# A cross-attention stage with key and value products of 64 rows side by side, and its first two key tiles as plain fp32 products

## The chip, the cores and the metric

The kernel runs on the 8 cores of one Trainium2 chip. Each core computes 4 of the 32 batch entries with the same program; the cores exchange nothing. The metric is the device time of the slowest core, in microseconds (us).

## The reference, cut to what matters

One layer of a perceiver: cross-attention (stage A), self-attention with a relative bias (stage B), and a quantised feed-forward (stage C), each with a residual and a layer norm ahead of it. The change lies in stage A, where keys and values come from the context (256 tokens of 192 features for each batch entry) through a weight with a low-rank addition:

```
def _lora(t, down, up, alpha):
    return t @ down @ up * (LORA_W * alpha[0] / RANK)
q_in = x @ Wq + _lora(x, q_down, q_up, q_alpha)
org_ctx, ipa_ctx = context[:, :end, :], context[:, end:, :]      # end = 252
k_in = org_ctx @ Wk + _lora(org_ctx, k_down, k_up, k_alpha)
v_in = org_ctx @ Wv + _lora(org_ctx, v_down, v_up, v_alpha)
out = _attention(q_in, k_in, v_in) + _attention(q_in, ipa_ctx @ Wk_ipa, ipa_ctx @ Wv_ipa)
return out @ Wo + bo + _lora(out, o_down, o_up, o_alpha)
```

There are 16 heads of 64 and 64 query tokens per entry. `_attention` is softmax(q k / 8) v.

## The kernel before, in words

Every engine has its own program, written out by hand, and the engines meet in semaphores (`S[name]`); an engine runs its list strictly in order. A core's 4 entries are two tiles t of two entries (128 query rows). Heads are taken in 8 pairs, a pair filling 128 columns, so stage A is 16 steps i (tile t = i // 8, pair h = i % 8), run by the loop at lines 1466 to 1515 on TensorE (PE).

**Products of keys and values.** `merge` (VectorE, DVE, line 761) adds the low-rank product to the weight in place; `lora_product` (PE, line 1083) makes it. An fp32 number is then cut into a high part in float32r (a copy by ScalarE, ACT: `weight_high`, line 489; of the context by DVE: `ctx_high`, line 751) and a low part, the rest (DVE `keys_low`, `values_low`; GpSimd, POOL, `values_low` for the second half, and `split_ctx`). The 192 features are 128 rows and a rest of 64; the host lays the rest out twice, in partitions 0 to 63 and again in 64 to 127 (`by_rows`, line 1570). `keys(i)` (line 1145) makes one pair's keys of a tile's 512 tokens, and `values(j)` (line 1161) the values of 128 tokens for 4 pairs. Each is five float32r products over 128 rows and 512 columns: high by high, high by low and low by high of the first 128 features, then two for the rest, where `ctx_re` holds the high parts in its lower partitions and the low ones in its upper. `keys` writes `k_bank`, `values` writes `v_bank`, one bank of PSUM each, so the next `keys` waits for `key_copy` (ACT, line 507) and the next `values` for `value_copy` (ACT, line 512).

**A step.** In step i PE does: `scores` for two pairs (odd i), `keys(i + 3)`, `pv(i - 1)` (probabilities by values, line 1207), `values(i + 4)`, `transposes(i)` (of the probabilities, line 1194). Between these, at given steps, stand others: `queries(1)` (i = 2), the low-rank products of the output weight (i = 2, 4), the transposes of the quantised feed-forward weights (i = 5, 7, 8), `a_project` (i = 9, 14), and the first parts of stage B (i from 11). ACT copies keys, takes the exponentials (`exps`), copies values and transposed probabilities. DVE takes maxima, normalises, copies outputs (`head_outputs`) and quantises the feed-forward weights.

**The start.** PE keeps busy on zeros until the low-rank products of the key weight can run; after `merge("k", 1)` come `first_transposes` (of the normalised input), `lora_product` for q and v, `keys(0)`, `keys(1)`, `queries(0)`, `keys(2)`, `keys(3)`, `image_products(0)` and `values(0)`, `image_keys(0)` (both for the 4 image tokens), more low-rank products, `scores(0)`, `values(1)` to `values(3)`. DVE has `xnT_copy` (of the transposed input) ahead of the merges of q and v. `lora_product("k", 3)` takes the bank of the image tokens and so waits for `image_keys_copy(0)` on ACT.

**Stage B's middle.** `skew` (SyncE, SP, line 304) writes the relative scores to DRAM and reads them back slanted, for each tile; for the second tile its reads wait for the additions of `logits(0, 1)` on DVE; POOL then masks them (`causal`), and `logits(1, 0)` waits for that.

PE runs a matmul as a tile of the array given by its rows and columns. Where two matmuls stand on different rows (or columns) of the array, and write different banks or partitions, the trace shows them starting together.

Of the kernel before, what the change touches and what calls it, by code (L numbers as in the profile page):

```python
# [18 lines left out]
F32 = mybir.dt.float32  # L19
# [7 lines left out]
P = 128  # L27
# [19 lines left out]
G = 4  # L47
# [3 lines left out]
CK, CP = 2, CD // 2  # L51
CR = CD - P
HK = HID // P
# [25 lines left out]
def wait(eng, sem, value):  # L79

    if value >= 1:
        eng.wait_ge(sem, value)


def build(nc, d, out):
    ctx = ExitStack()
    with ctx:
        def sb(name, shape, dt=F32, scope=ctx):
            return scope.enter_context(nc.sbuf_tensor(name, shape, dt))
# [50 lines left out]
        a_wq = sb("a_wq", [P, DK, ID])  # L140
        wk_hi, wk_lo = (sb(f"wk_{n}", [P, 2, ID], F32R) for n in ("hi", "lo"))
        a_wo = sb("a_wo", [P, PAIRS, D])
        wv_lo = sb("wv_lo", [P, 2, ID], F32R)
        with ExitStack() as scope:
# [4 lines left out]
        with ExitStack() as scope:  # L149
            ctx_hi = [sb(f"ctx_hi{i}", [P, TB * CTX], F32R, scope) for i in range(TILES)]  # L150
            ctx_lo = [sb(f"ctx_lo{i}", [P, TB * CTX], F32R, scope) for i in range(TILES)]
            ctx_re = [sb(f"ctx_re{i}", [P, TB * CTX], F32R, scope) for i in range(TILES)]
            kT = [sb(f"kT{i}", [P, TB, CTX], F32, scope) for i in range(RING)]
            v = [sb(f"v{i}", [P, KEY_TILES, G * P], F32, scope) for i in range(2)]
        with ExitStack() as scope:
# [8 lines left out]
            yo = [sb(f"yo{i}", [P, D], F32, scope) for i in range(TILES)]  # L164
        sb("a_space", [P, (3 * TILES * TB * CTX + RING * TB * CTX + 2 * KEY_TILES * G * P)])

# [105 lines left out]
        def _(sp):  # L272
# [75 lines left out]
            sp.wait_ge(S["wk_split"], 4)  # L348
            sp.wait_ge(S["wv_split"], 3)
            sp.wait_ge(S["lora_full"], nth("q", 3))  # L350
# [36 lines left out]
        def _(pool):  # L387
# [7 lines left out]
            def split_ctx(t):  # L395

                low = slice(CR, P)
                pool.wait_ge(S["ctx_hi_ready"], 2 * t + 2)
                pool.tensor_tensor(ctx_lo[t][:], ctx_raw[:, 0, :], ctx_hi[t][:].bitcast(F32), ALU.subtract).then_inc(S["ctx_lo_ready"], 1)

                pool.wait_ge(S["ctx_lo_ready"], t + 1)
                pool.tensor_tensor(ctx_re[t][low], ctx_raw[low, 1, :], ctx_re[t][low].bitcast(F32), ALU.subtract).then_inc(S["ctx_split"], 1)
                pool.wait_ge(S["ctx_split"], t + 1)

            def values_low():

                cols = slice(HALF, 2 * HALF)
                pool.wait_ge(S["wv_hi_ready"], 4)
                pool.wait_ge(S["wv_split"], 2)
                pool.tensor_tensor(wv_lo[:, :, cols], a_wv[:, :, cols], wv_hi[:, :, cols].bitcast(F32), ALU.subtract).then_inc(S["wv_split"], 1)  # L410

# [76 lines left out]
        def _(act):  # L488
# [18 lines left out]
            def key_copy(i):  # L507
                act.wait_ge(S["k_full"], i + 1)
                act.activation(kT[i % RING][:, :, 0:ORG], k_bank[:].rearrange("p (b j) -> p b j", b=TB)[:, :, 0:ORG],  # L509
                               ACT.Copy).then_inc(S["k_done"], 1)  # L510

            def value_copy(j):

                m = P if j % 2 == 0 else P - IPA
                act.wait_ge(S["v_full"], j + 1)
                act.activation(v[j // G % 2][0:m, j % G, :], v_bank[0:m, :], ACT.Copy).then_inc(S["v_done"], 1)  # L516

# [106 lines left out]
            for i in range(STEPS):  # L624
# [63 lines left out]
        def _(dve):  # L688
# [62 lines left out]
            def ctx_high(t):  # L751

                dve.wait_ge(S["ctx_in"], 16 * (t + 1))
                dve.tensor_copy(ctx_hi[t][:], ctx_raw[:, 0, :]).then_inc(S["ctx_hi_ready"], 1)
                dve.tensor_copy(ctx_re[t][:], ctx_raw[:, 1, :]).then_inc(S["ctx_hi_ready"], 1)

# [17 lines left out]
            def keys_low(h):  # L774

                cols = slice(h * HALF, (h + 1) * HALF)
                for k in range(2):
                    dve.wait_ge(S["wk_hi_ready"], 2 * h + k + 1)
                    dve.tensor_tensor(wk_lo[:, k, cols], a_wk[:, k, cols], wk_hi[:, k, cols].bitcast(F32), ALU.subtract).then_inc(S["wk_split"], 1)

            def values_low():

                for k in range(2):
                    dve.wait_ge(S["wv_hi_ready"], k + 1)
                    dve.tensor_tensor(wv_lo[:, k, 0:HALF], a_wv[:, k, 0:HALF], wv_hi[:, k, 0:HALF].bitcast(F32), ALU.subtract).then_inc(S["wv_split"], 1)

# [289 lines left out]
        def _(pe):  # L1076
# [68 lines left out]
            def keys(i):  # L1145
                t, h, n, p = group(i)
                if i == 0 or i == G:

                    pe.wait_ge(S["wk_split"], 2 * n + 2)
                if h == 0:  # L1150
                    pe.wait_ge(S["ctx_split"], t + 1)

                wait(pe, S["k_done"], i)
                cols = slice(h * P, (h + 1) * P)
                parts = ((wk_hi[:, 0, cols], ctx_hi[t]), (wk_hi[:, 0, cols], ctx_lo[t]), (wk_lo[:, 0, cols], ctx_hi[t]),
                         (wk_hi[:, 1, cols], ctx_re[t]), (wk_lo[:, 1, cols], ctx_re[t]))
                for k, (w, c) in enumerate(parts):
                    m = pe.matmul(k_bank[:], w, c[:], start=(k == 0), stop=(k == len(parts) - 1))  # L1158
                m.then_inc(S["k_full"], 1)

            def values(j):
                n, tile = j // G, j % G
                t = n // GROUPS
                if j == 0 or j == G:

                    pe.wait_ge(S["wv_split"], n + 2)
                    pe.wait_ge(S["lora_merged"], nth("k", 1))
                pe.wait_ge(S["ctx_split"], t + 1)

                wait(pe, S["v_done"], j)  # L1170
                at, cols = slice(tile * P, (tile + 1) * P), half_of(n)
                parts = ((ctx_hi[t], wv_hi[:, 0, cols]), (ctx_hi[t], wv_lo[:, 0, cols]), (ctx_lo[t], wv_hi[:, 0, cols]),
                         (ctx_re[t], wv_hi[:, 1, cols]), (ctx_re[t], wv_lo[:, 1, cols]))
                for k, (c, w) in enumerate(parts):
                    m = pe.matmul(v_bank[:], c[:, at], w, start=(k == 0), stop=(k == len(parts) - 1))  # L1175
                m.then_inc(S["v_full"], 1)
# [281 lines left out]
            lora_product("k", 3)  # L1458
# [7 lines left out]
            for i in range(STEPS):  # L1466
# [161 lines left out]
```

## Time and profile before

| | |
|---|---|
| two runs shown | 180.36 and 181.67 us, median 181.02 us |
| the profiled execution | 176.45 us |
| its span, slowest core (6) | 174.7 us; the cores have 172.0 to 174.7 |
| granted PE clock, mean of core 6 | 0.987 |
| PE busy (matmuls) | 159.1 us, 91% of the span |
| DVE, ACT, POOL busy | 108.5, 76.8, 30.9 us |
| DMA, share of 16 engines | 35.4% on the queue that SP fills |

How to read it: the span runs from the first to the last instruction of a core; 1.75 us of the execution's 176.45 lie outside it. Matmuls are pipelined, so the start of one and the start of the next say more than the duration of one. An fp32 matmul stands in the trace as two records, a float32r one as a single record. All float32r rows are written `f32`.

### The profile page before, as it was taken

The numbers are of one execution on the slowest core, as the hardware profiler recorded it, in microseconds if no ns is written. First come the engines' busy times: TensorE is split into PE (matmuls) and PEld (weight loads), VectorE is DVE, ScalarE is ACT, GpSimd is POOL, SyncE is SP. The second block draws the span as 40 slices with busy tenths as digits, with TensorE's granted clock in tenths as the row PEclk, the third lists the DMA queues.
The fourth block names the chain that finished last, engine by engine and source line by source line (L and its number), as shares of the span: only waits on it lengthen the run. The fifth ranks groups of instructions, "written<-read, shape, count | busy, mean of one in ns | idle before, by whom it ended". The sixth has DMA issues, their size and how long they took to land.

```text
span 174.7 us, 4387 instructions; the slowest of 8 cores (172.0 to 174.7 us)
## 1 busy us (share of the span) xinstructions
PE 159.1 (91%) x1768; PEld 110.5 (63%) x1768; DVE 108.5 (62%) x312; ACT 76.8 (44%) x186; POOL 30.9 (18%) x46
## 2 busy tenths in 40 slices
PE   5998898799999999999999999999998959998763
PEld 1336644347867688686887779786688825873331
DVE  0877208593749799996284355604279359457992
ACT  2022445817357566586336653521233325226421
POOL 3050004100704042251000000001400040001560
PEclk9999999999999999999999999999999987999998
DMA  4799999987000000008940060036013400000001
GB/s 121 249 280 234 280 273 247 293 269 273 2 0 0 8 0 0 4 0 339 294 164 1 26 216 5 0 134 114 0 76 102 75 4 2 0 6 0 0 2 60
DMA packets 14603, 18.12 MB, mean 104 GB/s; under 512 B 5579, under 2 KB 9939, under 8 KB 14582
## 3 DMA queue, kind: packets, MB, share of 16 engines
q1 hardware_dynamic: 14582, 17.84, 35.4%
q8 instruction: 14, 0.23, 0.6%
q14 instruction: 7, 0.06, 0.1%
HBM read 16.45 MB, written 1.32 MB: 102 GB/s over the span
## 4 chain that ended last, share of the span: by engine, by line
PE 71%; DVE 11%; ACT 7%; DMA 4%; issue 3%; SPq 1%; POOL 0%; DVEq 0%
PE bank L1158 11%; PE bank L1175 11%; PE bank L1229 9%; PE bank L1306 7%; PE bank L1335 5%; PE bank L1222 5%; PE bank L1191 5%; PE bank L1142 4%; DMA a_wk<-in_Wk 4%; PE bank L1204 4%; PE bank L1116 2%; DVE hs L957 2%; DVE c_u L833 2%; PE bank L1097 2%; ACT pr L532 2%
## 5 line engine op out<-in xcount | busy, mean ns | idle before, releaser
L509 ACT ACTIVATE kT<-bank 128x504 f32<-128x504 f32 x16 | 9.4, 590 | 20.5 <-PE bank L1158 20.3
L1389 PE MATMUL bank<-fcrow,ones 128*128 128x512 bf16 x48 | 13.2, 430 | 2.0 <-POOL fcrow L462 2.0
L532 ACT ACTIVATE pr<-bank,negmax 128x252 f32<-128x252 f32 x32 | 14.6, 465 | 0.0
L516 ACT ACTIVATE v<-bank 128x512 f32<-128x512 f32 (+1 forms) x16 | 9.6, 599 | 8.7 <-PE bank L1175 8.7
L813 DVE COPY oT<-bank 128x128 f32<-128x128 f32 x16 | 4.6, 286 | 12.6 <-PE bank L1222 12.6
L1222 PEld LDWEIGHTS bank<-pT,v 128*64 128x64 f32 x256 | 8.8, 137 | 5.1 <-issue 3.5
L807 DVE TENSOR_SCALAR pr<-pr,rinv 128x252 f32<-128x252 f32 x32 | 11.1, 388 | 0.6
L426 POOL TENSOR_TENSOR w_q<-w_raw,w_unit 128x1024 bf16<-128x1024 f32 x4 | 7.7, 1917 | 20.9 <-DVE w_raw L857 20.9
L442 POOL TENSOR_TENSOR rstd<-var,minus_half 128x1 f32<-128x1 f32 x3 | 1.7, 553 | 54.7 <-DVE var L703 44.0
L1222 PE MATMUL bank<-pT,v 128*64 128x64 f32 x256 | 10.9, 228 | 0.0
L792 DVE TENSOR_REDUCE negmax<-bank 128x2 f32<-128x504 f32 x16 | 10.7, 671 | 0.0
L1389 PEld LDWEIGHTS bank<-fcrow,ones 128*128 128x128 bf16 x48 | 5.0, 107 | 9.1 <-issue 3.5
L538 ACT ACTIVATE pT<-bank 128x512 f32<-128x512 f32 x16 | 9.5, 596 | 1.1 <-PE bank L1204 1.1
L1204 PE MATMUL bank<-ident,pr 128*128 128x128 f32 x64 | 9.9, 277 | 0.0
L1175 PE MATMUL bank<-wv_hi,ctx_hi 128*128 128x512 f32 x16 | 8.0, 498 | 1.7 <-ACT v L516 1.7
L1191 PE MATMUL bank<-kT,qT 64*64 64x256 f32 x128 | 8.8, 388 | 0.6 <-ACT pr L532 0.6
L1335 PE MATMUL bank<-b_wv,bxnT 128*128 128x512 f32 x16 | 9.3, 723 | 0.0
L1158 PE MATMUL bank<-ctx_hi,wk_hi 128*128 128x512 f32 x16 | 7.9, 495 | 1.4 <-ACT kT L509 1.4
L1204 PEld LDWEIGHTS bank<-ident,pr 128*128 128x128 f32 x64 | 7.6, 141 | 2.1 <-issue 0.3
L1229 PE MATMUL bank<-a_wo,oT 128*128 128x256 f32 x32 | 8.1, 392 | 0.4 <-DVE oT L813 0.4
L1306 PEld LDWEIGHTS bank<-bxnT,b_wq 128*64 128x64 f32 x256 | 7.8, 138 | 1.1 <-issue 1.1
L420 POOL COPY kT<-kipa 128x8 f32<-128x8 f32 x16 | 2.8, 202 | 31.8 <-ACT kipa L505 26.8
(163 smaller groups left out, 362.5 us busy)
## 6 DMA issues: line engine op xcount, KB each, us to landing
w_ipa<-in_W_ipa SPq DMA_DIRECT2D x4, 384.0 KB, 12.5
ctx_raw<-in_ctxT SPq DMA_DIRECT2D x2, 512.0 KB, 10.1
a_wk<-in_Wk SPq DMA_DIRECT2D x2, 512.0 KB, 9.8
a_wq<-in_Wq SPq DMA_DIRECT2D x2, 512.0 KB, 10.4
a_wv<-in_Wv SPq DMA_DIRECT2D x2, 512.0 KB, 10.0
a_wo<-in_Wo SPq DMA_DIRECT2D x1, 1024.0 KB, 9.5
w_raw<-in_w_fc SPq DMA_DIRECT2D x1, 1024.0 KB, 5.7
w_raw<-in_w_proj SPq DMA_DIRECT2D x1, 1024.0 KB, 8.7
```

The lines of the kernel that those rows point to most:

```text
L532: m = act.activation(pr[q][:, b, 0:ORG], s_view[q][:, b, 0:ORG], ACT.Exp, bias=negmax[q][:, 0, b:b + 1], accum_out=sums[q][:, 0, b:b + 1])
L792: dve.tensor_reduce(negmax[q][:, 0, :], s_view[q][:, :, 0:ORG], AX.X, ALU.max, negate=True)
L807: dve.tensor_scalar(pr[q][:, b, 0:ORG], pr[q][:, b, 0:ORG], rinv[q][:, 0, b:b + 1], None, ALU.mult)
L1158: m = pe.matmul(k_bank[:], w, c[:], start=(k == 0), stop=(k == len(parts) - 1))
L1175: m = pe.matmul(v_bank[:], c[:, at], w, start=(k == 0), stop=(k == len(parts) - 1))
L1191: m = pe.matmul(s_view[hh][b * T:(b + 1) * T, p, :], q[head, b, :], key[head, b, :], start=True, stop=True)
L1204: m = pe.transpose(pt_bank[:, n * P:(n + 1) * P], pr[i % 2][:, b, j * P:(j + 1) * P], ident[:])
L1222: m = pe.matmul(pv_bank[k * DH:(k + 1) * DH, b * T:(b + 1) * T], v[n % 2][:, 2 * b + j, col:col + DH], pT[i % 2][:, 2 * k + j, b * T:(b + ...
L1229: m = pe.matmul(dst[:, 0:D], o[:, k].rearrange("p b n -> p (b n)"), w[:, k, :], start=(k == 0), stop=(k == PAIRS - 1))
L1306: m = pe.matmul(dst[b * T:(b + 1) * T, n * T:(n + 1) * T], w[:, k, col:col + DH], bxnT[t][:, k, b * T:(b + 1) * T], start=(k == 0), stop=( ...
L1335: m = pe.matmul(b_v_bank[t][h][:], bxnT[t][:, k, :], b_wv[:, k, h * 512:(h + 1) * 512], start=(k == 0), stop=(k == DK - 1))
L1389: pe.matmul(spare[:], ones[:], fcrow[:, 0:512], start=True, stop=True)
```

## The change: what it does

The rest's two products are cut differently. Before, both were 128 rows high: (high, low) of the context by the high weight twice, then by the low weight twice. Now the high weight of the rest holds its high part in one half of the partitions and its low part in the other, so one product of 128 rows over the context's high part gives high by high and low by high, and one product of 64 rows is left, high weight by low context. For `keys` that one lies in the lower 64 partitions and is its last product; for `values` it lies in the upper 64 and is its first. `values(i + G)` moves from behind `pv(i - 1)` to right behind `keys(i + 3)`, and at the start `values(0)` to right behind `keys(3)`. The context's rest now has a high and a low tile of all 128 partitions.

Keys of tiles 0 and 1 become plain fp32 products of the merged weight and the raw context (`first_keys`), in `k_bank` and `v_bank`, ahead of `first_transposes`; their last products, of 64 rows, lie in the two halves of the array. ACT copies them, and the third, before the value weights' high halves. Since values of a later group now come ahead of `pv`, `value_copy` and `image_values` get a wait for it. `load_ctx(1)` waits for the first keys. On ACT one `weight_copy` of step 8 moves behind `exps`, and in stage B `b_queries(1, 1)` moves ahead of `b_transposes(0, 0)`.

```diff
 # SP
+                if n >= 2:
+                    sp.wait_ge(S["pv_full"], G * (n - 1))          # image_values(n)
...
             sp.wait_ge(S["ctx_split"], 1)
+            sp.wait_ge(S["k_full"], 2)
             load_ctx(1)
 # POOL
-                pool.tensor_tensor(ctx_re[t][low], ctx_raw[low, 1, :], ctx_re[t][low].bitcast(F32), ALU.subtract).then_inc(S["ctx_split"], 1)
+                pool.tensor_tensor(rest_lo[t][:], ctx_raw[:, 1, :], rest_hi[t][:].bitcast(F32), ALU.subtract).then_inc(S["ctx_split"], 1)
...
-                pool.tensor_tensor(wv_lo[:, :, cols], a_wv[:, :, cols], wv_hi[:, :, cols].bitcast(F32), ALU.subtract).then_inc(S["wv_split"], 1)
+                pool.tensor_tensor(wv_lo[:, cols], a_wv[:, 0, cols], wv_hi[:, 0, cols].bitcast(F32), ALU.subtract).then_inc(S["wv_split"], 1)
+                pool.tensor_tensor(wv_hi[LOW, 1, cols], a_wv[LOW, 1, cols], wv_hi[LOW, 1, cols].bitcast(F32), ALU.subtract).then_inc(S["wv_split"], 1)
 # ACT
             key_copy(0)
             key_copy(1)
+            key_copy(2)
             weight_high("v", 0, wv_hi, a_wv, "wv_hi_ready")
             query_copy(0)
-            key_copy(2)
             key_copy(3)
+            value_copy(0)
             image_copy(0)
-            value_copy(0)
...
                 if i == 8:
                     weight_copy(2)
-                    weight_copy(3)
...
                     exps(i + 1)
+                if i == 8:
+                    weight_copy(3)
 # DVE, keys_low (values_low alike, with LOW)
+                dve.wait_ge(S["wk_hi_ready"], 2 * h + 1)
+                dve.tensor_tensor(wk_lo[:, cols], a_wk[:, 0, cols], wk_hi[:, 0, cols].bitcast(F32), ALU.subtract).then_inc(S["wk_split"], 1)
+                dve.wait_ge(S["wk_hi_ready"], 2 * h + 2)
+                dve.tensor_tensor(wk_hi[HIGH, 1, cols], a_wk[HIGH, 1, cols], wk_hi[HIGH, 1, cols].bitcast(F32), ALU.subtract).then_inc(S["wk_split"], 1)
 # PE, keys(i)
-                         (wk_hi[:, 1, cols], ctx_re[t]), (wk_lo[:, 1, cols], ctx_re[t]))
+                         (wk_hi[:, 1, cols], rest_hi[t][:]), (wk_hi[LOW, 1, cols], rest_lo[t][LOW]))
...
+            def first_keys():
+                pe.wait_ge(S["lora_merged"], nth("k", 1))
+                pe.wait_ge(S["ctx_in"], 16)
+                for i, dst in enumerate((k_bank, v_bank)):
+                    pe.matmul(dst[:], a_wk[:, 0, i * P:(i + 1) * P], ctx_raw[:, 0, :], start=True, stop=False)
+                for i, (dst, rows) in enumerate(((k_bank, LOW), (v_bank, HIGH))):
+                    pe.matmul(dst[:], a_wk[rows, 1, i * P:(i + 1) * P], ctx_raw[rows, 1, :], start=False, stop=True).then_inc(S["k_full"], 1)
 # PE, values(j)
-                parts = ((ctx_hi[t], wv_hi[:, 0, cols]), (ctx_hi[t], wv_lo[:, 0, cols]), (ctx_lo[t], wv_hi[:, 0, cols]),
-                         (ctx_re[t], wv_hi[:, 1, cols]), (ctx_re[t], wv_lo[:, 1, cols]))
+                parts = ((rest_lo[t][HIGH, at], wv_hi[HIGH, 1, cols]), (rest_hi[t][:, at], wv_hi[:, 1, cols]),
+                         (ctx_hi[t][:, at], wv_hi[:, 0, cols]), (ctx_hi[t][:, at], wv_lo[:, cols]), (ctx_lo[t][:, at], wv_hi[:, 0, cols]))
 # PE, order at the start
-            pe.wait_ge(S["lora_merged"], nth("k", 1))
+            first_keys()
             first_transposes()
...
-            keys(0)
-            keys(1)
+            keys(2)
             queries(0)
-            keys(2)
             keys(3)
+            values(0)
             image_products(0)
-            values(0)
-            image_keys(0)
             lora_product("v", 2)
             lora_product("v", 3)
+            image_keys(0)
 # PE, order in step i
                 if 0 < i < STEPS - 3:
                     keys(i + 3)
+                if i + G < STEPS:
+                    values(i + G)
...
                 if i:
                     pv(i - 1)
...
-                if i + G < STEPS:
-                    values(i + G)
 # PE, stage B
+            b_queries(1, 1)
             b_transposes(0, 0)
-            b_queries(1, 1)
             b_keys(1, 1)
```

## Rows read from the trace of the kernel before

**Rows 1.** The page, part 4: chain of waits, shares of the span by engine.
```profile
PE 71%; DVE 11%; ACT 7%; DMA 4%; issue 3%; SPq 1%; POOL 0%; DVEq 0%
```
**Rows 2.** Stretch of core 6: us, then engine busy (instructions), clock, DMA.
```profile
36.00:80.00 44.00, 44.00 (x402) 31.86 (x399) 35.24 (x103) 26.65 (x71) 11.79 (x16) 1.00 0.17 57
```
**Rows 3.** Chain of waits at the start: start us, us, what (records).
```profile
11.58 0.66 PE bank L1105 x4
12.23 1.07 PE bank L1097 x8
13.30 1.37 PE bank L1158 x5
14.69 0.60 ACT kT L509
...
15.34 1.42 PE bank L1158 x5
16.76 1.78 PE bank L1142 x16
...
21.81 1.84 PE bank L1116 x8
...
26.98 1.02 PE bank L1191 x16
```
**Rows 4.** Timeline of PE, values at the start; idle before and releaser in brackets.
```profile
30.14 0.47 PE L1175 MATMUL bank<-wv_hi,ctx_hi 128*128 128x512 f32 x1 [0.78 <-ACT v L516]
...
34.85 0.47 PE L1175 MATMUL bank<-wv_hi,ctx_hi 128*128 128x512 f32 x1 [0.90 <-ACT v L516]
```
**Rows 5.** Timeline of PE, waits in steps 9 and 13.
```profile
80.55 1.09 PE L1191 MATMUL bank<-kT,qT 64*64 64x256 f32 x16 [0.37 <-ACT pr L532]
...
102.78 1.09 PE L1191 MATMUL bank<-kT,qT 64*64 64x256 f32 x16 [0.24 <-ACT pr L532]
```
**Rows 6.** Timeline of POOL, stage B: mask of the second tile's relative scores.
```profile
139.34 2.35 POOL L434 TENSOR_SCALAR_AFFINE_SELECT ex<-ex 64x1024 f32<-64x1024 f32 x2 [14.96 <-DMA ex<-z_scratch]
```
**Rows 7.** Timeline of PE, one step: start, us, line, rows*columns of the tile, count.
```profile
51.23 0.50 PE L1158 MATMUL bank<-ctx_hi,wk_hi 128*128 128x512 f32 x1
51.57 0.40 PE L1158 MATMUL bank<-ctx_lo,wk_hi 128*128 128x512 f32 x1
...
52.27 0.40 PE L1158 MATMUL bank<-ctx_re,wk_lo 128*128 128x512 f32 x1
52.60 0.69 PE L1222 MATMUL bank<-pT,v 128*64 128x64 f32 x16
53.21 0.50 PE L1175 MATMUL bank<-wv_hi,ctx_hi 128*128 128x512 f32 x1
...
54.25 0.40 PE L1175 MATMUL bank<-wv_lo,ctx_re 128*128 128x512 f32 x1
54.49 0.60 PE L1204 MATMUL bank<-ident,pr 128*128 128x128 f32 x4
```
**Rows 8.** Chain of waits, stage B: two fp32 products of values.
```profile
123.52 1.72 PE bank L1335 x4
```
**Rows 9.** Timeline of PE around products of 32 rows in step 4.
```profile
57.82 0.40 PE L1175 MATMUL bank<-wv_lo,ctx_re 128*128 128x512 f32 x1
58.14 1.14 PE L1095 MATMUL bank<-factors_o 32*128 32x256 f32 x8
59.21 0.66 PE L1204 MATMUL bank<-ident,pr 128*128 128x128 f32 x4
```
**Rows 10.** Timeline of PE around products of 64 rows in stage B.
```profile
108.89 1.14 PE L1295 MATMUL bank<-b_nd,rT 64*128 64x256 f32 x8
109.95 0.69 PE L1222 MATMUL bank<-pT,v 128*64 128x64 f32 x16
```
**Rows 11.** Timeline of DVE and ACT at the start: merges of q; image keys' copy.
```profile
13.60 1.39 DVE L772 SCALAR_TENSOR_TENSOR a_wq<-bank,alpha,a_wq 128x512 f32<-128x512 f32 x2
...
25.53 0.22 ACT L505 ACTIVATE kipa<-bank 128x64 f32<-128x64 f32 x1
```

More of the change, by code:

```diff
@@ L51 @@
 CK, CP = 2, CD // 2
-CR = CD - P
+LOW, HIGH = slice(0, P // 2), slice(P // 2, P)
 HK = HID // P
@@ L140, in build @@
         a_wq = sb("a_wq", [P, DK, ID])
-        wk_hi, wk_lo = (sb(f"wk_{n}", [P, 2, ID], F32R) for n in ("hi", "lo"))
+        wk_hi, wk_lo = sb("wk_hi", [P, 2, ID], F32R), sb("wk_lo", [P, ID], F32R)
         a_wo = sb("a_wo", [P, PAIRS, D])
-        wv_lo = sb("wv_lo", [P, 2, ID], F32R)
+        wv_lo = sb("wv_lo", [P, ID], F32R)
         with ExitStack() as scope:
@@ L151, in build @@
             ctx_lo = [sb(f"ctx_lo{i}", [P, TB * CTX], F32R, scope) for i in range(TILES)]
-            ctx_re = [sb(f"ctx_re{i}", [P, TB * CTX], F32R, scope) for i in range(TILES)]
+            rest_hi = [sb(f"rest_hi{i}", [P, TB * CTX], F32R, scope) for i in range(TILES)]
+            rest_lo = [sb(f"rest_lo{i}", [P, TB * CTX], F32R, scope) for i in range(TILES)]
             kT = [sb(f"kT{i}", [P, TB, CTX], F32, scope) for i in range(RING)]
@@ L348, in _ @@
             sp.wait_ge(S["wk_split"], 4)
-            sp.wait_ge(S["wv_split"], 3)
+            sp.wait_ge(S["wv_split"], 4)
             sp.wait_ge(S["lora_full"], nth("q", 3))
@@ L395, in split_ctx @@
             def split_ctx(t):
-                low = slice(CR, P)
                 pool.wait_ge(S["ctx_hi_ready"], 2 * t + 2)
@@ L515, in value_copy @@
                 act.wait_ge(S["v_full"], j + 1)
+                if j % G == 0 and j // G >= 2:
+                    act.wait_ge(S["pv_full"], j - G)
                 act.activation(v[j // G % 2][0:m, j % G, :], v_bank[0:m, :], ACT.Copy).then_inc(S["v_done"], 1)
@@ L776, in keys_low @@
                 cols = slice(h * HALF, (h + 1) * HALF)
-                for k in range(2):
-                    dve.wait_ge(S["wk_hi_ready"], 2 * h + k + 1)
-                    dve.tensor_tensor(wk_lo[:, k, cols], a_wk[:, k, cols], wk_hi[:, k, cols].bitcast(F32), ALU.subtract).then_inc(S["wk_split"], 1)
+                dve.wait_ge(S["wk_hi_ready"], 2 * h + 1)
+                dve.tensor_tensor(wk_lo[:, cols], a_wk[:, 0, cols], wk_hi[:, 0, cols].bitcast(F32), ALU.subtract).then_inc(S["wk_split"], 1)
+                dve.wait_ge(S["wk_hi_ready"], 2 * h + 2)
+                dve.tensor_tensor(wk_hi[HIGH, 1, cols], a_wk[HIGH, 1, cols], wk_hi[HIGH, 1, cols].bitcast(F32), ALU.subtract).then_inc(S["wk_split"], 1)
             def values_low():
-                for k in range(2):
-                    dve.wait_ge(S["wv_hi_ready"], k + 1)
-                    dve.tensor_tensor(wv_lo[:, k, 0:HALF], a_wv[:, k, 0:HALF], wv_hi[:, k, 0:HALF].bitcast(F32), ALU.subtract).then_inc(S["wv_split"], 1)
+                cols = slice(0, HALF)
+                dve.wait_ge(S["wv_hi_ready"], 1)
+                dve.tensor_tensor(wv_lo[:, cols], a_wv[:, 0, cols], wv_hi[:, 0, cols].bitcast(F32), ALU.subtract).then_inc(S["wv_split"], 1)
+                dve.wait_ge(S["wv_hi_ready"], 2)
+                dve.tensor_tensor(wv_hi[LOW, 1, cols], a_wv[LOW, 1, cols], wv_hi[LOW, 1, cols].bitcast(F32), ALU.subtract).then_inc(S["wv_split"], 1)
             def maxima(i):
@@ L1146, in keys @@
                 t, h, n, p = group(i)
-                if i == 0 or i == G:
+                if i == 2 or i == G:
                     pe.wait_ge(S["wk_split"], 2 * n + 2)
+                    pe.wait_ge(S["ctx_split"], 1)
                 if h == 0:
                     pe.wait_ge(S["ctx_split"], t + 1)
-                wait(pe, S["k_done"], i)
+                wait(pe, S["k_done"], i if i > 2 else 1)
                 cols = slice(h * P, (h + 1) * P)
-                parts = ((wk_hi[:, 0, cols], ctx_hi[t]), (wk_hi[:, 0, cols], ctx_lo[t]), (wk_lo[:, 0, cols], ctx_hi[t]),
-                         (wk_hi[:, 1, cols], ctx_re[t]), (wk_lo[:, 1, cols], ctx_re[t]))
+                parts = ((wk_hi[:, 0, cols], ctx_hi[t][:]), (wk_hi[:, 0, cols], ctx_lo[t][:]), (wk_lo[:, cols], ctx_hi[t][:]),
+                         (wk_hi[:, 1, cols], rest_hi[t][:]), (wk_hi[LOW, 1, cols], rest_lo[t][LOW]))
                 for k, (w, c) in enumerate(parts):
-                    m = pe.matmul(k_bank[:], w, c[:], start=(k == 0), stop=(k == len(parts) - 1))
+                    m = pe.matmul(k_bank[:], w, c, start=(k == 0), stop=(k == len(parts) - 1))
                 m.then_inc(S["k_full"], 1)
+            def first_keys():
[5 more added lines that the diff above has]
+                    pe.matmul(dst[:], a_wk[rows, 1, i * P:(i + 1) * P], ctx_raw[rows, 1, :], start=False, stop=True).then_inc(S["k_full"], 1)
             def values(j):
@@ L1164, in values @@
                 if j == 0 or j == G:
-                    pe.wait_ge(S["wv_split"], n + 2)
+                    pe.wait_ge(S["wv_split"], 2 * n + 2)
                     pe.wait_ge(S["lora_merged"], nth("k", 1))
                 pe.wait_ge(S["ctx_split"], t + 1)
+                if j == 0:
+                    pe.wait_ge(S["k_done"], 2)
                 wait(pe, S["v_done"], j)
                 at, cols = slice(tile * P, (tile + 1) * P), half_of(n)
-                parts = ((ctx_hi[t], wv_hi[:, 0, cols]), (ctx_hi[t], wv_lo[:, 0, cols]), (ctx_lo[t], wv_hi[:, 0, cols]),
-                         (ctx_re[t], wv_hi[:, 1, cols]), (ctx_re[t], wv_lo[:, 1, cols]))
+                parts = ((rest_lo[t][HIGH, at], wv_hi[HIGH, 1, cols]), (rest_hi[t][:, at], wv_hi[:, 1, cols]),
+                         (ctx_hi[t][:, at], wv_hi[:, 0, cols]), (ctx_hi[t][:, at], wv_lo[:, cols]), (ctx_lo[t][:, at], wv_hi[:, 0, cols]))
                 for k, (c, w) in enumerate(parts):
-                    m = pe.matmul(v_bank[:], c[:, at], w, start=(k == 0), stop=(k == len(parts) - 1))
+                    m = pe.matmul(v_bank[:], c, w, start=(k == 0), stop=(k == len(parts) - 1))
                 m.then_inc(S["v_full"], 1)
```

6 lines of the change are left out of this document (3 added, 3 removed).

## Prediction

> **What bounds the kernel now.** I read the chain of waits first: PE holds 71% of the span [rows 1]. Then the stretches: from 36 to 80 us PE is busy 44.00 of 44.00 us, at clock 1.00, with DVE at 35.24 and ACT at 26.65 [rows 2]. There a change is worth what it takes from or puts on PE's own sequence. Ahead of that PE has gaps: it waits for a key copy of 0.60 us between `keys(0)` and `keys(1)` (14.67 to 15.34; again ahead of `keys(3)`) [rows 3], and for value copies 0.78 and 0.90 us [rows 4]. Two small waits for exponentials lie in steps 9 and 13 (0.37, 0.24) [rows 5]. Behind 127 us the path leaves PE: POOL's mask waits 14.96 us for the slanted reads and ends at 141.69 [rows 6], and what follows of the second tile hangs on it. So what counts is when stage A ends.
>
> **A switch of tile, from the step's timeline.** In [rows 7] the five key products start 0.23 us apart, except at the ends: first to second 0.34, last to `pv` 0.33. `pv` uses another tile (128*64). Where the tile stays the same, values to transposes, the gap is 0.24. So a change of tile costs 0.10 at the end of the old block (the array empties) and 0.11 at the start of the new (its weights are loaded in the open): 0.21 us between blocks of 128 columns. Does a change of rows alone cost it too? A record of an fp32 product of 512 columns takes 0.43 [rows 8], one of 256 then 0.215. In [rows 9] values (128*128) to products of 32*128 take 0.32 from start to start, not 0.23, and the eight records, two streams of four side by side, take 1.07 (58.14 to 59.21) where four need 0.86. The rest, 0.21, is the same price. [Rows 10] show it for 64*128: 1.06 for eight records in two halves, not 8 x 0.215 = 1.72. So 64-row products do run side by side, but between two switches. For a switch at the new pair the bounds are 0 and 0.21; I take 0.21, since [rows 9] are the nearest: rows alone change there, between tiles of 128 columns.
>
> The Trainium skill (TensorEngine Tiling (Array Packing), Key Properties) says that changing the tiling mode, and not just the tile, drains the engine. It speaks against this change, and [rows 9] agree, with 0.32 against 0.23.
>
> **A plain step.** Before, keys to transposes: 51.23 to 54.49 = 3.26 [rows 7]. After: four key products 0.34 + 0.23 + 0.23 + 0.33 = 1.13; the pair 0.23 + 0.21 = 0.44; four value products 1.13; `pv` 0.61 as now (52.60 to 53.21); and the transposes, now behind another tile, 0.06 more (0.66 against 0.60 [rows 7, 9]). Sum 3.37: one product of 0.23 saved, two switches bought, and the one that moving `pv` saves is nearly given back at the transposes. That is **+0.11 us**, not a gain. Pairs stand in steps 1 to 11. Eight are plain: +0.88. In steps 2 and 9 PE has 128*128 work behind `pv`, so moving saves less: before 1.36 + 1.16, after 1.13 + 0.44 + 1.13, +0.18 each. In step 4 low-rank products already follow the values: -0.02. In step 12 `keys(15)` ends in a 64-row product with no partner: +0.21. Sum +1.41. Against it: the 0.37 in step 9 goes (one `weight_copy` no longer stands ahead of those exponentials, and PE is late anyway), and the 0.24 in step 13 hides step 12's price. Steps 1 to 12 come to **+0.8 us**.
>
> **The start.** `first_keys`: an fp32 product of 512 columns is two records of 0.43. Two full ones 1.72, the two halves side by side 0.86, loads and two drains about 0.4: 3.0 us, in place of 1.37 + 0.67 + 1.42 for `keys(0)` and `keys(1)` with the gap [rows 3]: PE gains 0.4. But `first_transposes`, at 11.58 before, now start at 14.6. Behind `xnT_copy` on DVE stand the merges of q and of v; `xnT_copy` can start at 15.3, the low-rank products (1.07) end at 16.3, both merges of q (1.39 [rows 11]) at 17.8, which is when `queries(0)` may start, 16.76 before. `keys(2)` (1.6 with its lone half) fills 16.2 to 17.8. Then queries 1.78, `keys(3)`, pair and `values(0)` about 2.6, image products 1.84: 24.2, where before image products (to 23.65 [rows 3]) and a value block of 1.36 ended at 25.0. Yet `lora_product("k", 3)` still waits for the image keys' copy, which ends near 25.8 as now (25.53 + 0.22 [rows 11]): the low-rank products of v now stand ahead of the image keys. `scores(0)` starts at about 26.9, 26.98 before [rows 3]. Gain so far: 0.
>
> Then `values(1)` to `values(4)` each begin with a lone 64-row product: five products still, and one switch more, 0.22 (two where a 128*128 block comes before). They stand in a chain with ACT's copies, `values(1)`, copy, `values(2)`, copy, exponentials and high halves of k, copy of `values(3)`, `values(4)` [rows 4]; three of the four lie on it: **+0.7 us** at `transposes(0)`.
>
> **What is free.** The low parts on DVE and POOL are as many columns as before, on DVE ahead of the use, on POOL under idle time. `load_ctx(1)` waits for 14.7, about when SP reaches it. `value_copy` and `image_values` wait for a `pv` 0.7 us later than their values; behind them on ACT stands `pt_copy`, which needs later transposes anyway, and on SP only loads for stage B. `head_outputs` comes 1.3 us later in DVE's list, but normalising runs a step ahead. Should one of these covers fail, the step pays it on PE, some tenths each time. `b_queries(1, 1)` fills a wait of half a us ahead of the transposes, beside POOL's path [rows 6]: 0.
>
> **Sum**: 0.8 + 0.7 = +1.5 us on the profiled execution, 176.45 to 177.9. The runs shown have a median of 181.02, 4.57 above it, and no row says where that lies; I carry the difference over: **182.5 us**.
>
> **Rivals.**
> *The change of rows does not drain* (the load for one half slips under the running product). Then a plain step has 9 products without a break: 0.34 + 7 x 0.23 + 0.33 + 0.61 + 0.06 = 2.95, -0.31; eight of them -2.5, steps 2, 4, 9 -0.9, the wait of step 9 -0.2, nothing for the values at the start: -3.6, **177.4 us**, faster. It decides where a switch at the pair costs under 0.15 us, below which a plain step is shorter than now. For it: two halves start together; against: [rows 9, 10]. Chance 0.14. The Trainium skill (TensorE: Matmul & The Clock Gate, Measured speedup vs the span model) gives a pack the length of one matmul and about 4 ns for each further tile; by that alone the pair would cost one product, and no row here shows such a pack without its two switches.
> *The start gives more.* If the copies for the image and for the values run earlier than I have them (ACT is free of key copies by then), the 0.8 us gained by 24.2 reaches `scores(0)`, and the total is +0.5: **181.5**. Chance 0.22.
> *The value weights come late.* Low parts of v now end at about 20.5 (17.8 on DVE, two merges 1.4, a copy on ACT 0.6, a subtraction 0.7), 0.2 ahead of the pair that needs them; if the chain slips by a merge or two (0.7 each), PE stands at `values(0)` and all moves: +3.0, **184.0**. Chance 0.12.
>
> **Numbers.** The forecast gets 0.52. Range 178.4 to 184.5: it holds the forecast, the better start and the late weights, with the spread of the runs (0.65 either side of 181.02), and below them a pair that drains at one end only (about 179.5); the first rival and the tails, together 0.2, are left out. About what a measurement can tell is 2%, 3.6 us: the first rival lies on that line, so faster 0.09; slower needs the late weights and more, 0.08; within 2% 0.83.
>
> **What would show it.** In the profile after: start of the lone or paired half 0.33 behind the last full key product, and the next value product 0.33 behind the pair (right), or 0.23 twice (first rival). Keys to transposes in a plain step 3.37 or 2.95. `scores(0)` near 26.9, and the transposes of step 0 about 0.7 later than before. Wrong it would be if PE had gaps in 36 to 80 us that I don't have, DVE or ACT being late.

## The result, and the profile after

The changed kernel takes 180.78 us (median of 43 runs, 179.04 to 187.12), beside 181.20 us (42 runs, 175.78 to 185.92) for the kernel before on the same chip. The ratio of the two is 1.018, 95% interval 1.0135 to 1.0227; it compares only the runs of each kernel within some 1.5% of its fastest, while the medians are of all runs. So it is some 1.4 to 2.3% slower (1.8% of 181.20 is 3.3 us), and whether that is more than 2% is not decided. Forecast were 182.5 us from 181.02, a ratio of 1.008.

What the cores show in the profiled execution (182.36 us):

```profile
core: us from the first to the last instruction, mean granted TensorE clock
core 0: 176.5 us, clock 1.000
core 1: 180.6 us, clock 0.976
core 2: 176.2 us, clock 0.990
...
core 5: 175.2 us, clock 0.995
```

Core 1, the slowest, is not the one to read: it waited 3.1 us for a late load, of which more below. Core 0 stands for the others. First its start (chain of waits, in order of time: start, us, what):

```profile
12.52 1.98 PE bank L1180 x4
14.51 1.06 PE bank L1182 x4
15.57 0.59 PE bank L1117 x4
...
18.85 2.02 PE bank L1154 x16
20.87 1.35 PE bank L1171 x5
22.22 1.15 PE bank L1201 x5
23.37 1.84 PE bank L1128 x8
...
27.96 1.02 PE bank L1217 x16
```

`first_keys` take 3.05 us (12.52 to 15.57), `values(0)` start without a gap, and `scores(0)` start at 27.96. The merge ahead of all this ended at 12.48, where it ended at 11.53 on the core of [rows 3], so `scores(0)` come 15.48 us behind it, 15.45 before.

Now a plain step, in order of time (start, us, engine, line, tiles, rows*columns):

```profile
63.72 0.47 PE L1171 MATMUL bank<-ctx_hi,wk_hi 128*128 128x512 f32 x1
64.03 0.40 PE L1171 MATMUL bank<-ctx_lo,wk_hi 128*128 128x512 f32 x1
64.26 0.40 PE L1171 MATMUL bank<-ctx_hi,wk_lo 128*128 128x512 f32 x1
64.50 0.39 PE L1171 MATMUL bank<-rest_hi,wk_hi 128*128 128x512 f32 x1
64.82 0.49 PE L1171 MATMUL bank<-rest_lo,wk_hi 64*128 64x512 f32 x1
64.82 0.49 PE L1201 MATMUL bank<-wv_hi,rest_lo 64*128 64x512 f32 x1
65.24 0.50 PE L1201 MATMUL bank<-wv_hi,rest_hi 128*128 128x512 f32 x1
...
66.06 0.40 PE L1201 MATMUL bank<-wv_hi,ctx_lo 128*128 128x512 f32 x1
66.38 0.69 PE L1248 MATMUL bank<-pT,v 128*64 128x64 f32 x16
67.00 0.66 PE L1230 MATMUL bank<-ident,pr 128*128 128x128 f32 x4
```

The halves start together, as the change intends. But the pair starts 0.32 behind the last full key product and the next value product 0.42 behind the pair; full products of [rows 7] stand 0.23 apart. Keys to transposes are 3.28 us, 3.26 in [rows 7], and the transposes themselves now take 0.06 more (0.66 against 0.60).

For the rest I use two stretches that come out alike, within 0.1 us, on the cores of both kernels that wait for no load; for the experiments below the value of most cores is given. **A1** runs from the end of the second merge of the key weight to the first weight load of `transposes(0)`; **A2** from there to the first load of `b_queries`. Inside A2, a step is counted from the first product of one step's transposes to that of the next.

| kernel | A1 | A2 | A1 + A2 against before |
|---|---|---|---|
| before | 24.33 | 67.95 | |
| changed | 25.07 | 69.88 | +2.67 |

What follows is as long as it was: from `b_queries` to the end 69.1 us in both (median of 8 cores), and the merge ends at 12.2 and 12.0. So the loss lies in stage A: 0.74 at the start, 1.93 in the steps.

### The profile page after: what moved, and what is told of

It reads as the page before. It is cut to its first block, busy times and chain, and to the rows that moved or that the text cites. A ratio compares the mean times of both kernels' runs of the same rounds, so it can differ in the third digit from the quotient of the medians.

```text
span 180.6 us, 4389 instructions; the slowest of 8 cores (175.2 to 180.6 us)
## 1 busy us (share of the span) xinstructions
PE 164.3 (91%) x1766; PEld 107.7 (60%) x1766; DVE 107.9 (60%) x312; ACT 77.0 (43%) x186; POOL 31.1 (17%) x47
## 4 chain that ended last, share of the span: by engine, by line
PE 60%; SPq 13%; DVE 11%; DMA 9%; issue 3%; ACT 2%; POOL 0%; DVEq 0%
PE bank L1171 10%; DMA w_ipa<-in_W_ipa 9%; PE bank L1332 9%; PE bank L1201 7%; PE bank L1255 6%; PE bank L1248 5%; PE bank L1230 4%; PE bank L1217 4%; PE bank L1154 3%; SPq L281 3%; SPq L285 3%; SPq L332 2%; PE bank L1361 2%; SPq L290 2%; PE bank L1128 2%
## 5 line engine op out<-in xcount | busy, mean ns | idle before, releaser
L1415 PE MATMUL bank<-fcrow,ones 128*128 128x512 bf16 x48 | 12.5, 413 | 2.0 <-POOL fcrow L467 2.0
L819 DVE TENSOR_SCALAR pr<-pr,rinv 128x252 f32<-128x252 f32 x32 | 10.4, 369 | 0.6
L1201 PE MATMUL bank<-wv_hi,rest_lo 64*128 64x512 f32 x16 | 8.2, 510 | 1.6 <-ACT v L524 1.6
L1201 PE MATMUL bank<-wv_hi,rest_hi 128*128 128x512 f32 x16 | 8.3, 521 | 0.0
L1332 PE MATMUL bank<-bxnT,b_wq 128*64 128x64 f32 x256 | 8.3, 223 | 0.0
L1332 PE MATMUL bank<-bxnT,b_wk 128*64 128x64 f32 x256 | 8.3, 223 | 0.0
```

The source lines that it names most:

```text
L819: dve.tensor_scalar(pr[q][:, b, 0:ORG], pr[q][:, b, 0:ORG], rinv[q][:, 0, b:b + 1], None, ALU.mult)
L1201: m = pe.matmul(v_bank[:], c, w, start=(k == 0), stop=(k == len(parts) - 1))
L1332: m = pe.matmul(dst[b * T:(b + 1) * T, n * T:(n + 1) * T], w[:, k, col:col + DH], bxnT[t][:, k, b * T:(b + 1) * T], start=(k == 0), stop=( ...
L1415: pe.matmul(spare[:], ones[:], fcrow[:, 0:512], start=True, stop=True)
```

## The experiments

Each was timed beside the kernel before. Ratios of kernels that were not timed together moved by more than A1 and A2 allow (the changed kernel and `e_dma`, with the same products, lie 1.5% apart), so verdicts rest on the stretches, and on times only for kernels timed together. One more figure helps: of the eight cores of a run, the middle one (the median of their spans), which a single late core does not move.

**Which part costs?** Two kernels take the change apart. `e_order` is the kernel before with `values(i + 4)` behind `keys(i + 3)`:

```diff
                 if 0 < i < STEPS - 3:
                     keys(i + 3)
+                if i + G < STEPS:
+                    values(i + G)
...
-                if i + G < STEPS:
-                    values(i + G)
```

> The kernel before with one part of the change alone: values(i + 4) stands right behind keys(i + 3), with the waits this needs and weight_copy(3) behind exps. All products keep 128 rows, the start is as before. Two stretches are compared on each core: A1 from the end of merge('k', 1) to the first transposes of step 0 (24.33 us before, 25.07 changed), A2 from there to the first products of b_queries (67.95 before, 69.88 changed). Theory (the loss of A2 is the two switches that the 64-row pair brings): keys and values in one row save one switch of 0.21 and give back 0.06 at the transposes, 8 plain steps x -0.07, step 4 -0.2; the low-rank products of the output weight in step 2 (+0.37) and the wait for exponentials in step 9 (+0.2) belong to this order: A2 67.7, A1 24.33. Rival (the order itself is the loss: values ahead of pv make what hangs on pv late): A2 69.5 or more.

`e_full_rows` is the changed kernel with the 64-row products made 128 rows high:

```diff
-                         (..., (wk_hi[LOW, 1, cols], rest_lo[t][LOW]))
+                         (..., (wk_hi[:, 1, cols], rest_lo[t][:]))
-                parts = ((rest_lo[t][HIGH, at], wv_hi[HIGH, 1, cols]), ...
+                parts = ((rest_lo[t][:, at], wv_hi[:, 1, cols]), ...
```

> The changed kernel with the 64-row product of keys and of values made 128 rows high (the other half adds low weight by low context), so five products of 128 rows again, in the changed order and with the changed start. Theory (switches): A2 as in e_order, 67.7, for there is no pair; A1 25.07 - 0.7 = 24.4, since values(1) to values(3) no longer begin with a lone half. Rival (the start and the order cost it): A1 25.0 and A2 69.5 or more.

| kernel | A1 | A2 | time us (median, range) | ratio |
|---|---|---|---|---|
| e_order | 24.32 | 68.4 | 178.49 (177.62 to 181.07) | 0.9995 [0.994, 1.005] |
| e_full_rows | 24.16 | 68.37 | 181.35 (177.75 to 182.20) | none (4 runs) |

The order costs 0.4 in A2, the changed start by itself gains 0.17 in A1, and the 64-row cut costs 25.07 - 24.16 = 0.91 and 69.88 - 68.37 = 1.51: 2.42 of the 2.67. Step by step it costs 0.17 to 0.21 in steps 1 to 8, 10 and 12, where the prediction's two switches less one product make 0.19. In steps 9 (-0.22) and 11 (0.00) it costs nothing: PE waits for exponentials there, and waits longer without the pair (0.97 against 0.56 us in step 9, 0.17 against none in step 11). In step 13 a wait of 0.25 comes back, which hides step 12's 0.20. The plain step without the pair shows no gap:

```profile
68.71 0.39 PE L1171 MATMUL bank<-rest_lo,wk_hi 128*128 128x512 f32 x1
68.94 0.39 PE L1201 MATMUL bank<-wv_hi,rest_lo 128*128 128x512 f32 x1
69.16 0.39 PE L1201 MATMUL bank<-wv_hi,rest_hi 128*128 128x512 f32 x1
```

A2 of both is 0.7 above the 67.7 expected. Against the kernel before, the order saves 0.04 to 0.13 in steps 4 to 8, as forecast, and loses 0.22 in step 3, 0.65 in step 9 and 0.21 in step 11; step 10 gains 0.19.

**The lone halves.** `e_lone_full` gives 128 rows only to products without a partner.

```diff
 # PE, keys(i)
+                some = LOW if i + 1 >= G and i + 1 < STEPS and i != 2 else ALL
...
 # PE, values(j)
+                some = HIGH if j == 0 or j > G else ALL
+                parts = ((rest_lo[t][some, at], wv_hi[some, 1, cols]), ...
```

> The changed kernel where only the halves without a partner are 128 rows high: keys(2), keys(15), values(1) to values(4). The pairs stay. Theory (a lone half pays a switch and saves nothing): A1 24.4; A2 69.88 - 0.2 (values(4) in step 1), the saving in step 12 hidden by the wait of step 13: 69.7. Rival (the start is late by its order, with the plain products of the first keys ahead): A1 stays at 25.0.

A1 24.36, so 0.71 of the 0.74 are the lone halves. A2 69.88: `values(4)` stand ahead of the first transposes and so in A1, which I had counted wrongly, and the 0.20 saved in step 12 is waited for in step 13 (+0.21). Time 180.91 us, ratio 1.0118 [1.002, 1.0215].

**One switch less.** In `e_pair_last` the pair stands behind the full products, next to `pv`, which switches anyway (cut: with `True`, `keys` and `values` issue their four full products and hand back the operands of the half).

```diff
+            def pair(i, j):
+                w, c = keys(i, True)
+                x, y = values(j, True)
+                pe.matmul(k_bank[:], w, c, start=False, stop=True).then_inc(S["k_full"], 1)
+                pe.matmul(v_bank[:], x, y, start=False, stop=True).then_inc(S["v_full"], 1)
```

> The changed kernel with the pair moved behind the full products of both: four of keys, four of values, the two halves side by side, then pv. One switch is saved in each of steps 1 to 11, since pv switches anyway. Theory (0.21 us for each switch): A2 69.88 - 11 x 0.21 = 67.6, A1 unchanged, 25.07; a plain step from keys to transposes 3.16 us against 3.37. Rival (the pair runs slowly in itself, or something else is late in the step): A2 above 69.3.

A2 is 69.1 (time 181.51 us, ratio 0.998 [0.991, 1.005]). Most steps are 0.2 shorter than in the changed kernel (6.13 to 5.90 in step 2, 6.30 to 6.08 in step 3, 5.49 to 5.25 in step 6), as the price of a switch says, but steps 4, 7 and 11 are 0.14, 0.43 and 0.36 longer. PE and ACT around step 7's scores:

```profile
69.04 0.39 PE L1210 MATMUL bank<-wv_hi,ctx_lo 128*128 128x512 f32 x1
69.36 0.49 PE L1179 MATMUL bank<-rest_lo,wk_hi 64*128 64x512 f32 x1
69.36 0.49 PE L1180 MATMUL bank<-wv_hi,rest_lo 64*128 64x512 f32 x1
69.78 0.69 PE L1260 MATMUL bank<-pT,v 128*64 128x64 f32 x16
...
71.62 1.09 PE L1229 MATMUL bank<-kT,qT 64*64 64x256 f32 x16 [0.57 <-ACT pr L540]
```

```profile
69.88 0.59 ACT L514 ACTIVATE kT<-bank 128x504 f32<-128x504 f32 x1 [1.29 <-PE bank L1179]
70.37 0.20 ACT L538 ACTIVATE pr<-shift 128x8 f32<-128x8 f32 x1
```

The keys are full one block later, ACT copies them ahead of the exponentials, and the scores wait for those. `e_pair_exps` turns the two round on ACT:

```diff
-                if 0 < i < STEPS - 3:
+                if 0 < i < STEPS - 3 and i % 2:
                     key_copy(i + 3)
...
                     exps(i + 1)
+                if 0 < i < STEPS - 3 and i % 2 == 0:
+                    key_copy(i + 3)
```

> The changed kernel with the pair behind the full products of both (as in e_pair_last), and on ACT, in even steps, exps(i + 1) ahead of key_copy(i + 3). Theory (in e_pair_last the keys of a step are full about 1 us later, their copy stands ahead of the exponentials, and scores(3), scores(4) and others wait for those): the waits of 0.36, 0.59 and 0.34 in steps 3, 6 and 10 go, A2 69.10 - 1.3 = 67.8. Rival (the waits have another cause, DVE or the copies of values): A2 above 68.7.

Half a miss: step 7 falls from 5.34 to 4.70, but A2 is 69.9, worse than 69.1 (time 181.87, ratio 1.015 [1.007, 1.023]). PE's waits in the steps (who waited for whom: us, times, longest), on a core of `e_pair_last` and then of `e_pair_exps`:

```profile
PE bank L1229 <- ACT pr L540: 1.7, 3, 0.6
```

```profile
PE bank L1231 <- ACT kT L514: 2.5, 4, 1.2
```

The scores need the copied keys of the step just ahead as well as its exponentials; whichever ACT does second is late. I read late keys as the cost of this place, the order on ACT only picking the name of the wait; no run has the pair last with keys that are full as early as before.

**Mode or tile?** `e_pair_twice` issues each pair two times.

> As e_pair_exps, with each pair of steps 1 to 11 issued twice, so that the rest's low part is added twice. Theory (a change of mode drains the array, a further tile of the same mode does not): the second pair starts 0.23 us behind the first, and a plain step grows by 0.23. Rival (each pair of 64-row products drains by itself, whatever stood before): 0.42 us from the first to the second.

```profile
65.77 0.39 PE L1214 MATMUL bank<-wv_hi,ctx_lo 128*128 128x512 f32 x1
66.08 0.49 PE L1181 MATMUL bank<-rest_lo,wk_hi 64*128 64x512 f32 x1
66.09 0.49 PE L1182 MATMUL bank<-wv_hi,rest_lo 64*128 64x512 f32 x1
66.42 0.39 PE L1183 MATMUL bank<-rest_lo,wk_hi 64*128 64x512 f32 x1
66.42 0.39 PE L1184 MATMUL bank<-wv_hi,rest_lo 64*128 64x512 f32 x1
66.75 0.69 PE L1264 MATMUL bank<-pT,v 128*64 128x64 f32 x16
```

From the last full product to `pv` it is 0.98 us with two pairs and 0.74 with one (69.04 to 69.78): the second costs 0.24, one product. Its start is 0.34 behind the first's, not the 0.23 expected, as from the first to the second product of the blocks in [rows 7]; but the sum decides, and in undisturbed steps the growth is 0.22 to 0.25, where a drain for each pair would have made it 0.42. So the price is for entering and leaving the 64-row mode, not for each tile in it. The Trainium skill (TensorEngine Tiling (Array Packing), Key Properties) says the same, that changing the mode and not just the tile drains the engine, and this run agrees, with 0.24 inside the mode. By the Trainium skill (TensorE: Matmul & The Clock Gate, Measured speedup vs the span model) a pack takes one matmul and about 4 ns for each further tile. The second pair agrees with that, at 0.24; the first, with a change of mode on either side, took 0.42, and the measurement decides.

**The two waits.** `e_side` is the changed kernel with `lora_product("o", 0)` and `("o", 1)` in step 3 and with `weight_copy(2)` behind `exps(9)`.

> The changed kernel with two moves that leave every product as it is: lora_product('o', 0) and ('o', 1) stand in step 3 ahead of keys(6) instead of behind the transposes of step 2, where they wait for the copy of queries(1); on ACT weight_copy(2) stands behind exps(9) instead of ahead of it. Theory (the change of order brought these two waits, some 0.4 in step 2 and some 0.5 ahead of scores(5)): A2, from the first transposes of step 0 to the first products of b_queries, 69.88 - 0.9 = 69.0. Rival (only the pair costs; the waits come back at the next step): A2 69.6 to 69.9.

A2 70.4, time 184.21, ratio 1.0218 [1.009, 1.034]. One half held, the other fell. Step 9 goes from 9.10 to 8.58. In the changed kernel ACT shows why:

```profile
81.57 1.02 ACT L556 ACTIVATE pjT<-bank 128x1024 bf16<-128x1024 bf16 x1 [1.02 <-PE bank L1283]
82.49 0.20 ACT L538 ACTIVATE pr<-shift 128x8 f32<-128x8 f32 x1
```

Exponentials of step 9 stand behind a weight copy, for which ACT sits idle 1.02 us because its transposes now come behind `values(12)` on PE; `scores(5)` wait 0.56, 0.37 before [rows 5]. But step 3 grows from 6.30 to 7.34. PE and then ACT there, in `e_side`:

```profile
52.42 1.09 PE L1216 MATMUL bank<-kT,qT 64*64 64x256 f32 x16 [1.34 <-ACT pr L540]
```

```profile
50.67 0.60 ACT L531 ACTIVATE qT<-bank 128x512 f32<-128x512 f32 x1 [3.15 <-PE bank L1153]
51.17 0.20 ACT L538 ACTIVATE pr<-shift 128x8 f32<-128x8 f32 x1
```

What is late is `queries(1)`: PE makes them behind `values(6)`, ACT sits idle 3.15 us for them, and `exps(3)` stand behind their copy. The low-rank products only covered that wait.

In the changed kernel itself PE does not wait for the scores of step 3; the late copy shows in those low-rank products. The second of them writes the bank that `query_copy(1)` empties (`lora_bank_free`), so it can't start beside the first. PE there, changed and then before (both core 0):

```profile
51.13 1.51 PE L1107 MATMUL bank<-factors_o 32*128 32x256 f32 x8
52.57 1.09 PE L1217 MATMUL bank<-kT,qT 64*64 64x256 f32 x16
```

```profile
49.43 1.14 PE L1095 MATMUL bank<-factors_o 32*128 32x256 f32 x8
50.50 1.09 PE L1191 MATMUL bank<-kT,qT 64*64 64x256 f32 x16
```

From the first to the scores it is 1.44 us, before 1.07: 0.37 of step 3's +0.42. In `best_full` below, where `queries(1)` come early, it is 1.06 again (50.19 to 51.25).

**The late load.** In the changed kernel's profile `image_products(1)` on core 1 wait 3.1 us for the second half of the image weights, on cores 3 and 4 some 0.5. In the eight profiles of kernels with the old order of loads (the changed one, `e_order`, `e_full_rows`, `e_lone_full`, `e_pair_last`, `e_side`, `e_pair_exps`, `e_pair_twice`) 14 of 64 cores wait so, up to 4.7 us; of the kernel before's own 8 none, though four of the 14 are in `e_order`, whose start and loads are those of the kernel before. `e_dma` loads them first:

```diff
+            load_ipa(1)
             sp.wait_ge(S["ctx_split"], 1)
             sp.wait_ge(S["k_full"], 2)
             load_ctx(1)
-            load_ipa(1)
+            sp.dma_start(bias_o[:], d["bo"].partition_broadcast(P)).then_inc(S["ld_bo"], 16)
...
 # DVE
-                if i == 0:
-                    add_bias("a", 0)
...
                 if i == 0:
...
-                    ctx_high(1)
+                if i == 1:
+                    ctx_high(1)
+                    add_bias("a", 0)
```

> The changed kernel with every product as it is, and the loads in another order: load_ipa(1) ahead of load_ctx(1) and of its waits, and the three broadcast biases behind both; on DVE ctx_high(1) and add_bias('a', 0) in step 1 instead of step 0. Theory (what spreads the cores of one run, and so sets the time of the slowest, is the landing of the second half of w_ipa, for which image_products(1) in step 1 waits on some cores): the stretch from the transposes of step 0 to those of step 1 is 6.9 us on all cores, where it was 6.92 to 13.15 in the profile of the changed kernel; time about 178 us. Rival (all loads of the start share one rate, and another one is late then): some core still has 8 us or more there, or is as late at the merges; time about 180.8 as now.

The stretch to the transposes of step 1 is the same on all 8 cores (6.92 to 6.94, by first weight loads), and in none of the four kernels with this order (the three below are the others) does a core wait for this second half. Time 180.40 us (178.93 to 181.08), ratio 1.0032 [0.999, 1.008]: no run lies above 181.08 any more, where the changed kernel's reach 187.12, but 178 us was too low. The products did not become cheaper, whatever this ratio says: the middle core takes 176.9 us here and 176.8 in the changed kernel, against 174.5 in the kernel before timed beside this one.

**All together.** `best_full` has 128 rows everywhere, this load order, `queries(1)` and its copy at the head of step 2, `weight_copy(2)` behind `exps(9)`, and on DVE the bias works of step 8 behind `maxima(9)`. `best_rows` puts back the 64-row products alone. `e_before_dma` is the kernel before with the load order alone. All three were timed together.

> The changed kernel with products of 128 rows everywhere (as e_full_rows), the loads in the order of e_dma, queries(1) and its copy at the head of step 2, weight_copy(2) behind exps(9), and on DVE the two bias works of step 8 behind maxima(9). Theory (what is left of the change is its start and its order; the waits in steps 2, 3 and 9 came with that order): A1 24.16, A2 68.37 - 0.35 - 0.5 = 67.5, in all 0.6 us less than the kernel before on every core; with the load order (in e_dma 1.5% off the changed kernel) a ratio of 0.98 to 0.99. Rival (the waits move on to the next step, and the load order only helped by chance): A2 68.2 or more, ratio 1.00.

> best_full with the 64-row products of keys and values put back, the only difference. Theory (0.19 us for each pair, 0.21 for each lone half): A1 + 0.9, A2 + 1.5, and 1.3% above best_full in time. Rival (the 64-row cut was dear only where other waits stood around it): A2 within 0.7 of best_full, time within 0.5%.

> The kernel before with the load order of e_dma and nothing else. Theory (the late half of w_ipa holds back a core of the kernel before just as often): A1 and A2 as before, the time 1% or more below before, ratio 0.985 to 0.99. Rival (the kernel before, whose load of the second context doesn't wait for the first keys, isn't held by it): ratio 1.00.

| kernel | A1 | A2 | time us (median, range) | ratio |
|---|---|---|---|---|
| before | | | 179.84 (176.38 to 184.34) | |
| best_full | 24.17 | 66.96 | 176.70 (175.78 to 177.27) | 0.9966 [0.991, 1.002] |
| best_rows | 25.05 | 68.84 | 179.17 (178.38 to 180.06) | 1.0112 [1.006, 1.017] |
| e_before_dma | 24.32 | 67.95 | 177.25 (176.12 to 177.81) | 0.9997 [0.994, 1.005] |

With the waits of steps 2, 3 and 9 gone the 64-row cut costs 0.88 + 1.88 = 2.8 us in the stretches, 2.5 us (1.4%) in time, now in step 9 too (0.18); only in step 11 does a wait of 0.19 in `best_full` still hide it. Step 3 falls to 5.79 (from 6.10 in `e_full_rows`), step 9 to 8.30 (from 9.32). `best_full` is 1.15 us shorter than the kernel before over A1 and A2, and its middle core takes 173.1 us against 174.2. All its times lie below the lowest of the changed kernel (179.04). Its median of all runs is 3.1 us lower than before's, but the load order alone lowers that by 2.6 while the ratio stays at 0.9997 and the middle core at 174.0: that order changes how often a core is late, and not what the others take. Whether the image weights are what is late in the kernel before is argued from `e_order`; no trace of it shows the wait. By the ratio `best_full` can't be told from no change, and my 0.98 to 0.99, which counted the load order as 1.5%, was wrong for that reason.

## Why the prediction was right or wrong

- **The price of a switch (0.21) and the pair (two switches, one product saved): right**, 0.17 to 0.21 for each pair, shown by `e_full_rows`, again by `best_rows`, and from the other side by `e_pair_last`. The gaps were 0.32 and 0.42, where the sum had 0.33 and 0.44 (the 0.33 that it named as the second sign left out the load in the open). The first rival (no drain, 177.4) is excluded.
- **The plain step, +0.11: right**, +0.14, +0.13 and +0.14 in steps 6 to 8; +0.09, +0.07, 0.00 and +0.19 in steps 1, 5, 10 and 11, on average 0.11 (in step 11 it is a wait that came with the order, not the pair). From keys to transposes 3.28 stand against 3.37; the sum had counted the 0.06 of the transposes' own block into it, so that 3.31 is what compares.
- **Step 4, -0.02, and step 12, +0.21 hidden in step 13: right in kind**, +0.06, and +0.25 with -0.20.
- **Steps 2 and 3: wrong**, +0.64 for 0.29. Step 2 itself came as forecast, +0.22 for 0.18. The step that failed is taking step 3 for a plain one, +0.42 for 0.11: the sum counted only PE's own products when values moved ahead of `queries(1)`, and put what hangs on those over ACT at nothing. Their late copy held the second low-rank product, 0.37, and would have held the scores next (`e_side`).
- **Step 9: wrong in sign**, +0.43 for 0.18 - 0.37. "One `weight_copy` no longer stands ahead" is true, but the other waits for transposes that the move made later. "PE is late anyway" did not cover 0.4 us of ACT. These two are 0.97 of the 1.1 us by which the steps' +1.93 exceed +0.8. (The terms of that sum add to 1.43 rather than 1.41, which leaves +0.8 or +0.9.)
- **The start: right**, `first_keys` 3.05 for 3.0, `scores(0)` +0.03 for 0, A1 +0.74 for 0.7, of which the lone halves are 0.71. (The way to 24.2 us adds up to 24.0; counted from the merge, the image products ended at 24.26.) The rival of a better start and that of late value weights both fail: `scores(0)` gain nothing, and `values(0)` follow `keys(3)` without a gap.
- **Stage B's `b_queries(1, 1)` at 0: not contradicted**, 69.1 us behind it in both kernels.
- **The total**: +2.67 in stage A for +1.5, and a ratio of 1.018 for 1.008. In time 180.78 us lies inside the range, near the middle of it, and that is luck: the forecast carried over the 4.57 us between the profiled execution and the median, which late cores change from kernel to kernel and no term of the sum holds, and the median came out below the kernel before's 181.20. The ratio applied to 181.02 gives 184.3, near the upper end.

## What to carry to other kernels

Halving the rows of a product saves only what is left after two changes of mode, here 0.42 us against 0.23, so a pair alone does not pay. Two useful pairs in a row would save 0.46 for the same 0.42, about even: an estimate from these figures, as no run has them. A half of the rows that would stand empty can be filled with a harmless product instead (`e_full_rows`). A block moved on one engine must be followed through every other engine that it feeds: the two wrong terms were copies on ACT that came late, not work on PE. And where the slowest of eight cores is the metric, read the late cores and the middle one apart: one order of loads moved the median of the kernel before by 2.6 us and its middle core by 0.2.

## What had not been expected of the hardware

On core 1 the wait of 3.1 us for the image weights cost 6.2 us: step 1 took 13.15 us by first weight loads, 6.93 on core 0. Busy time by stretches of that core (stretch, its us, busy us of PE, PEld, DVE, ACT, POOL with counts, granted clock, DMA share, GB/s):

```profile
36.00:40.00 4.00, 2.86 (x25) 1.68 (x24) 2.84 (x9) 0.60 (x1) 0.00 (x0) 1.00 1.07 229
40.00:44.00 4.00, 2.09 (x6) 0.49 (x8) 1.36 (x6) 0.00 (x0) 0.00 (x0) 0.80 1.07 306
44.00:48.00 4.00, 4.00 (x11) 1.68 (x8) 0.00 (x0) 1.19 (x3) 0.00 (x0) 0.50 1.08 372
48.00:52.00 4.00, 4.00 (x32) 2.89 (x32) 1.65 (x8) 2.79 (x9) 0.52 (x2) 0.85 0.31 121
52.00:56.00 4.00, 4.00 (x38) 3.00 (x37) 2.75 (x6) 0.59 (x1) 2.65 (x5) 1.00 0.01 2
```

Behind the idle stretch PE is busy again but at a granted clock of 0.50, the 1.2 GHz level, until some way into the stretch from 48 us: the loss after the wait is as large as the wait. The load itself came late mostly because it was issued late. SyncE (its queue), core 0 and then core 1:

```profile
17.03 4.12 SPq L290 DMA_DIRECT2D w_ipa<-in_W_ipa  x2
```

```profile
22.96 7.43 SPq L290 DMA_DIRECT2D w_ipa<-in_W_ipa  x2
```

It began the two issues 5.93 us later on core 1 and took longer over them; the longest way from issue to landing of these weights was 16.2 us on core 1, 15.4 on core 0. The DMA engines of core 1 are all busy from 36 to 48 us (share 1.07, 1.07, 1.08). That the loads ahead in the queue are the reason fits `e_dma`, where this one stands ahead of them and no core waits for it; why SyncE was later on this core than on that, nothing here shows.
